# Maxima of attention scores: part of the score tiles copied to SBUF by ScalarE beside the projections, 472 units there in place of 365, and VectorE's work on them reordered

### What is the reference?

```python
qkv = jnp.einsum('btc,cd->btd', x, W_attn) + b_attn
q, k, v = heads(split(qkv))                    # x: (4, 4096, 1024), 16 heads of 64
att = jnp.einsum('bhqd,bhkd->bhqk', q, k) * 64 ** -0.5
att = jnp.where(causal, att, -inf)
att = softmax(att)                             # needs the maximum of every row of scores
y = jnp.einsum('bhqk,bhkd->bhqd', att, v)
```

### Which lines change?

The first phase now takes 472 units of the maxima (pairs 0 to 4 in full and the first three query groups of pair 5), three per projection, and the attention phase the other 168, at most one per step and in the second half of it. In the first phase the units use three PSUM tiles in turn (`px` as well), and the projections two single banks in place of four. Of the 8, 6, 4 or 2 units of a query tile (a "slot"), those marked E in `KINDS` are copied by ScalarE from PSUM to SBUF in bf16 (six buffers in memory that is idle then); those marked P are read from the bank by VectorE, with an elementwise maximum into a bf16 tile `top`. VectorE folds the copies into `top` later, with an elementwise maximum in SBUF, and reduces `top` once at the end of the slot. In the attention phase the units are reduced as before. TensorE attends to the first half of a step's weights now behind the first half of the next step's scores, and to the second behind the second. The load `spread(1)` comes later, since two of its tiles serve as buffers.

```diff
--- before.py
+++ after.py
@@ -274,11 +274,11 @@
             units = []
             for g in (range(NG) if p else reversed(range(NG))):
                 for sl in range(4):
-                    for side in range(2):
-                        for ci in range(4 - g):
+                    for ci in range(4 - g):
+                        for side in range(2):
                             lo = side * TC + (4 * g + sl) * 128 + ci * 512
                             n = min(512, (side + 1) * TC - lo)
-                            units.append((g, sl, side * (4 - g) + ci, side, ci, lo, n))
+                            units.append((g, sl, 2 * ci + side, side, ci, lo, n))
             return units
 
         units_of = [max_units(p) for p in range(NP)]
@@ -298,7 +298,7 @@
 
 
 
-            order, done, credit = [], 0, 0
+            order, done, credit, end = [], 0, 0, 5 * 80 + 32 + 24 + 16
             for x, unit in enumerate(projections):
                 while unit[1] >= 4 and maxima[done][1] <= unit[1] - 4:
                     order.append(maxima[done])
@@ -306,17 +306,19 @@
                 if x == len(projections) - 12:
                     order.append(("nm", 0, 0))
                 order.append(unit)
-                credit = min(credit + 9, 12)
-                while credit >= 4 and projections.index(needs(*maxima[done][1:])) < x:
+                credit = min(credit + 3, 4)
+                while credit >= 1 and done < end and projections.index(needs(*maxima[done][1:])) < x:
                     order.append(maxima[done])
                     done += 1
-                    credit -= 4
+                    credit -= 1
+            while done < end:
+                order.append(maxima[done])
+                done += 1
             return order, done
 
         first, early = phase_one()
 
         def beside():
-
 
 
             rows_at = {(0, 5): (0, 1), (1, 5): (0, 2), (2, 4): (0, 3), (2, 6): (1, 0)}
@@ -325,11 +327,7 @@
                 q, m = rows_at.get((g, i), (0, 0))
                 if (g, i) in rows_at and p + q < NP:
                     table[k][1].append(("nm", p + q, m))
-                elif i and done < len(maxima):
-                    table[k][1].append(maxima[done])
-                    done += 1
-                if (g, i) in ((0, 7), (0, 9), (0, 11), (0, 12), (1, 7), (1, 8)) and done < len(maxima):
-                    table[k][0].append(table[k][1].pop())
+                elif i < 13 - 4 * g and done < len(maxima):
                     table[k][1].append(maxima[done])
                     done += 1
                 if (p, g, i) == (NP - 1, 2, 6):
@@ -337,15 +335,55 @@
             assert done == len(maxima)
             return table
 
+        KINDS = {8: "EPEPEEPE", 6: "EPEEPE", 4: "EPEP", 2: "EP"}
+
+        def through_act(p, n):
+
+            g, place = units_of[p][n][0], units_of[p][n][2]
+            return KINDS[8 - 2 * g][place] == "E"
+
+        def vector_order():
+
+
+            order, held = [], []
+            for what, p, n in first:
+                if what == "nm":
+                    order += held + [("nm", p, n)]
+                    held = []
+                if what == "p1":
+                    g, sl, place = units_of[p][n][:3]
+                    if not through_act(p, n):
+                        order += [("banks", p, n)] + held
+                        held = []
+                    elif place:
+                        held.append(("copy", p, n))
+                    if place == 7 - 2 * g:
+                        held.append(("slot", p, g, sl))
+            return order + held
+
+        vector_first = vector_order()
+        taken = [("p1", p, n) for what, p, n in first if what == "p1" and through_act(p, n)]
+        ev = ([gap[:, i * 1024:(i + 1) * 1024] for i in range(4)]
+              + [qh[1][0][:, i * 1024:(i + 1) * 1024] for i in range(2)])
+        top = [qh[1][1][:, i * 1024:(i + 1) * 1024] for i in range(2)]
+
+        def by_head(ap, w):
+            return ap.rearrange("p (h n) -> p h n", h=2)[:, :, 0:w]
+
         units_at = beside()
         rows = [("nm", 0, 0)] + [u for halves in units_at for h in halves for u in h if u[0] == "nm"]
 
-        def attend_at(k):
-
-
-            if k > 1 and steps[k - 1][2] == 0:
+        def attend_at(k, o):
+
+
+            i = steps[k][2]
+            if k == 0 or (i, o) == (1, 0):
                 return []
-            return [k - 2, k - 1] if k > 2 and steps[k - 2][2] == 0 else [k - 1] if k else []
+            if i in (1, 2):
+                first = k - i
+                return {(1, 1): [(first, 0)], (2, 0): [(first, 1), (first + 1, 0)],
+                        (2, 1): [(first + 1, 1)]}[(i, o)]
+            return [(k - 1, o)]
 
         SH0 = [("s", i) for i in range(4)]
         EX = [("x", i) for i in range(NBLK)]
@@ -365,7 +403,8 @@
         def rank3(ap, n):
             return ap.rearrange("p (t e) -> p t e", e=n)
 
-        SINGLE = [4, 5, 6, 7]
+        SINGLE = [6, 7]
+        known = [-1]
         uses, owner, slot_of = [0] * 5, [None] * 8, {}
         v_first = {}
         for what, p, c in projections:
@@ -415,9 +454,12 @@
             def max_unit(p, n, ring):
                 g, sl, place, side, ci, lo, w = units_of[p][n]
                 s0 = (4 * g + sl) * 128
-                if n == 0 or needs(p, n) != needs(p, n - 1):
+                made = projections.index(needs(p, n))
+                if made > known[0]:
                     e.wait_ge(act.sem, act.at(*needs(p, n)))
-                x = X[slot(("p1", p, n), (dve, ("p1", p, n)), ring)]
+                    known[0] = made
+                reader = (act, ("ev", p, n)) if len(ring) > 1 and through_act(p, n) else (dve, ("p1", p, n))
+                x = X[slot(("p1", p, n), reader, ring)]
                 half = lambda t, h: t[h * 64:(h + 1) * 64]
                 for h in range(2):
                     i = mm(x[:, h * 512:h * 512 + w], half(qT[p % 4], h)[:, s0:s0 + 128],
@@ -489,17 +531,17 @@
             e.wait_ge(d_msk.sem, d_msk.at("all"))
             for what, p, n in first:
                 if what == "p1":
-                    max_unit(p, n, [0, 1])
+                    max_unit(p, n, [0, 1, 2])
                 elif what == "nm":
-                    nm_unit(p, n, [0, 1])
+                    nm_unit(p, n, [0, 1, 2])
                 else:
                     project(what, p, n)
             e.wait_ge(act.sem, act.at(*projections[-1]))
             for k, (p, g, i) in enumerate(steps):
                 for o in range(2):
                     score(p, g, i, o)
-                    for u in attend_at(k):
-                        attend(u, o)
+                    for u in attend_at(k, o):
+                        attend(*u)
                     for what, q, n in units_at[k][o]:
                         if what == "p1":
                             max_unit(q, n, [2])
@@ -678,6 +720,16 @@
                                      bias=ball[:, col:col + 1])
                 i.then_inc(act.sem, act.step(what, p, c))
 
+            def take(p, n):
+
+
+                x, w, r = X[slot_of[("p1", p, n)]], units_of[p][n][6], taken.index(("p1", p, n))
+                e.wait_ge(pe.sem, pe.at("p1", p, n))
+                if r >= 6:
+                    e.wait_ge(dve.sem, dve.at("ev", *taken[r - 6][1:]))
+                e.activation(by_head(ev[r % 6], w), by_head(x[:], w), AF.Copy
+                             ).then_inc(act.sem, act.step("ev", p, n))
+
             def log_sum(p, g):
                 e.wait_ge(pool.sem, pool.at("l", p, g))
                 r = rl[(p * NG + g) % 2]
@@ -693,6 +745,8 @@
             for what, p, n in first:
                 if what in ("k", "q", "v"):
                     project(what, p, n)
+                elif what == "p1" and through_act(p, n):
+                    take(p, n)
             for i in range(4):
                 e.wait_ge(d_vs[i].sem, d_vs[i].at(len(v_order) - 4 + i))
             for k, (p, g, i) in enumerate(steps):
@@ -789,6 +843,47 @@
                                  axis=AX).then_inc(dve.sem, dve.step("mxs", p, g))
                     e.wait_ge(dve.sem, dve.at("mxs", p, g))
 
+            behind = {}
+
+            def top_of(p, g, sl):
+
+                if sl % 2 in behind:
+                    e.wait_ge(dve.sem, dve.at(*behind[sl % 2]))
+                return top[sl % 2]
+
+            def from_banks(p, n):
+
+
+                g, sl, place, side, ci, lo, w = units_of[p][n]
+                t = top_of(p, g, sl)
+                other = t
+                e.wait_ge(pe.sem, pe.at("p1", p, n))
+                if place == 1:
+                    e.wait_ge(act.sem, act.at("ev", p, n - 1))
+                    other = ev[taken.index(("p1", p, n - 1)) % 6]
+                e.tensor_max(by_head(t, w), by_head(X[slot_of[("p1", p, n)]][:], w), by_head(other, w)
+                             ).then_inc(dve.sem, dve.step("p1", p, n))
+                if place == 1:
```

(42 more changed lines are left out.)

### Where does the old version spend its time?

One profiled execution on the slowest core, in us unless ns is written; L12 is line 12 of the kernel. 1 busy time (PEld: TensorE's weight loads), 2 busy tenths in 40 slices (PEclk: granted clock), 3 DMA queues, 4 the chain that ended last, 5 costly groups with the idle time before them and its releaser, 6 DMA issues.

```text
span 2399.7 us, 40698 instructions; the slowest of 8 cores (2389.5 to 2399.7 us)
## 1 busy us (share of the span) xinstructions
PE 2088.1 (87%) x15062; PEld 1169.7 (49%) x15062; DVE 1135.0 (47%) x1367; ACT 956.9 (40%) x1520; POOL 368.4 (15%) x458
## 2 busy tenths in 40 slices
PE   4983887868888888888889899999999999999977
PEld 2652443424333343333344346666666666666644
DVE  5373778787566656656653465211111111111274
ACT  1320221102777777777779452222222222222222
POOL 2010000000000100010001000133333333333140
PEclk9997998869999999999999999999999999999989
DMA  9439563428658868759669710325554552511633
GB/s 153 100 87 186 109 126 98 80 53 183 115 116 115 132 110 120 123 80 150 123 89 193 172 60 35 103 74 176 176 176 131 179 175 79 176 36 36 193 106 141
DMA packets 74268, 291.71 MB, mean 122 GB/s; under 512 B 26641, under 2 KB 26929, under 8 KB 57442
## 3 DMA queue, kind: packets, MB, share of 16 engines
q0 software_dynamic: 42720, 180.50, 39.9%
q1 hardware_dynamic: 31362, 108.62, 14.6%
HBM read 453.54 MB, written 129.50 MB: 243 GB/s over the span
## 4 chain that ended last, share of the span: by engine, by line
PE 71%; DVE 12%; issue 7%; DMA 4%; ACT 4%; POOL 0%; SPq 0%; DVEq 0%; ACTq 0%; POOLq 0%
PE pst L638 17%; PE px L617 17%; DVE mx L782 9%; PE pst L464 7%; PE py L483 7%; PE px L411 4%; PE px L423 3%; ACT att L704 3%; PE py L411 3%; PE pst L423 3%; PE pst L522 2%; DMA q_rows<-qT 2%; PE px L406 2%; PE py L406 2%; DMA v_rows<-vst 1%
## 5 line engine op out<-in xcount | busy, mean ns | idle before, releaser
L704 ACT ACTIVATE att<-pst 128x1024 bf16<-128x1024 f32 (+3 forms) x640 | 552.7, 894 | 162.1 <-PE pst L468 79.4
L756 ACT ACTIVATE hT<-px,b 128x256 bf16<-128x256 f32 x496 | 207.8, 471 | 665.5 <-PE px L617 412.9
L638 PE MATMUL pst<-wbuf,hT 128*128 128x512 bf16 x1984 | 447.3, 380 | 16.5 <-DVE xo L1122 16.4
L782 DVE TENSOR_REDUCE mx<-pst 128x2 f32<-128x1024 f32 (+3 forms) x365 | 373.0, 1068 | 176.7 <-PE pst L429 91.3
L782 DVE TENSOR_REDUCE mx<-px 128x2 f32<-128x1024 f32 (+3 forms) x275 | 289.3, 1052 | 245.6 <-PE px L423 130.0
L464 PE MATMUL pst<-qh,kh 128*128 128x512 bf16 (+3 forms) x1280 | 341.8, 349 | 41.0 <-ACT att L704 37.5
L617 PE MATMUL px<-xg,wbuf 128*128 128x256 bf16 x2944 | 325.4, 273 | 23.6 <-DVE xg L1009 23.1
L1009 DVE CAST xg<-py 128x512 bf16<-128x512 f32 x92 | 63.6, 692 | 571.6 <-PE py L597 571.6
L483 PE MATMUL py<-att,va 128*128 128x512 bf16 (+3 forms) x1280 | 330.4, 348 | 0.7 <-ACT att L704 0.7
L617 PEld LDWEIGHTS px<-xg,wbuf 128*128 128x128 bf16 x2944 | 286.3, 98 | 60.6 <-issue 27.8
L638 PEld LDWEIGHTS pst<-wbuf,hT 128*128 128x128 bf16 x1984 | 191.4, 98 | 230.0 <-issue 20.4
(11 more groups left out here) (187 smaller groups left out, 1731.4 us busy)
## 6 DMA issues: line engine op xcount, KB each, us to landing
ffn_w<-ffn_w POOLq DMA_DIRECT2D x72, 1024.0 KB, 14.8
v_rows<-vst SPq DMA_DIRECT2D x64, 256.0 KB, 8.7
va<-v_rows SPq DMA_DIRECT2D x8, 2048.0 KB, 30.2
wbuf<-ffn_w SPq DMA_DIRECT2D x16, 1024.0 KB, 6.7
y_rows<-yst SPq DMA_DIRECT2D x46, 256.0 KB
k_rows<-kT SPq DMA_DIRECT2D x8, 1024.0 KB, 12.5
kh<-k_rows SPq DMA_DIRECT2D x16, 512.0 KB, 7.7
xo<-x_own SPq DMA_DIRECT2D x16, 512.0 KB, 19.0
```

Of the source, the lines that this page charges most:

```text
L638: x = mm(pst[a][:, dc * 512:(dc + 1) * 512], hT[:, hc * 256 + a * 128:hc * 256 + (a + 1) * 128], wbuf[:, col:col + 512], start=(hc == 0), ...
L704: e.activation(att[k % 4][:, o * 1024:(o + 1) * 1024].rearrange("p (h n) -> p h n", h=2)[:, :, 0:n], X[o][:].rearrange("p (h n) -> p h n", ...
L756: x = e.activation(hT[:, hc * 256:(hc + 1) * 256], ps[hp % 2][:, o * 256:(o + 1) * 256], AF.Gelu, bias=b1[:, col:col + 1])
L782: e.reduce_max(mx[:, o:o + 2], x[:].rearrange("p (h n) -> p h n", h=2)[:, :, 0:w], axis=AX).then_inc(dve.sem, dve.step("p1", p, n))
```

### What were the times without the change?

| quantity | value |
|---|---|
| time, median of 3 | 2396.95 us (2396.74 to 2397.89) |
| the profiled execution's own time | 2401.55 us |
| its span on the slowest core | 2399.7 us (the eight cores: 2389.5 to 2399.7) |
| granted TensorE clock, mean per core | 0.96 of full speed |
| busy: PE, DVE, ACT, POOL | 2088.1, 1135.0, 956.9, 368.4 us |
| share of the chain of waits: PE, DVE, ACT, issue, DMA | 71%, 12%, 4%, 7%, 4% |

### What was predicted before the run?

It took the attention phase as bound by TensorE and ScalarE alternating, and the first phase as TensorE's work against its waits for VectorE: 2397 - 43 + 0 = 2354 us, range 2328 to 2386.

### Faster or slower?

Run time went down by 3.9%.

The changed kernel takes 2306.57 us against 2397.42 us before, a ratio of 0.9614 (95% interval 0.9595 to 0.9633), so 3.9% or 91 us less. That is in the forecast direction, but twice the forecast gain of 43 us, and outside the range of 2328 to 2386 us.

What follows compares the result with a forecast made beforehand.

Steps and rivals of the forecast that it cites:

- one price for every unit: Attention phase: each unit of the maxima costs TensorE 0.3 to 0.45 us; 107 fewer at 0.4 us save about 43 us.
- nothing from the first: First phase: added TensorE products and shorter waits for VectorE balance, about even, entered as 0 us in the sum.
- 53 us of added TensorE work: First phase: 107 more units, about 0.5 us each with the mask products, add about 53 us of TensorE time.
- 50 to 60 us less waiting for VectorE: First phase: TensorE's 85.8 us wait for VectorE shrinks by 50 to 60 us, through ScalarE's bank-freeing and a third tile.
- the wait behind a value tile: First phase: TensorE's 35.6 us wait behind a value store was to stay.
- 25 us more for 472 units: First phase: VectorE's work grows some 25 us over that for 365 units, if 16-bit SBUF operations run at about half cost.
- slot figures: First phase: VectorE's slot of eight units goes from about 9 us to an estimated 7 us.
- The strongest rival: First phase: full-cost, serial SBUF maxima add 90 us or more to VectorE, giving about 2440 us; chance of slower 0.08.

### Why was the prediction right in direction and wrong in size?

**What the change gained, and where.** A unit here is one product of 128 queries with up to 512 keys for a pair of heads, from whose PSUM tile the row maxima are taken; a step has two halves, and each half gives ScalarE one score tile to exponentiate. The change moved 107 of the 275 units of the attention phase into the first phase and let ScalarE copy part of the tiles there. The kernel went from 2397.4 to 2306.6 us. Of the 94 us between the two profiled spans, 83.3 us fell in the attention phase, 7.7 us in the first phase and 3.1 us behind them; by the medians of the cores it is 83.8 us in the attention phase and 12.9 us in the first. The attention phase lost exactly the time that ScalarE had waited for TensorE's scores, 162.1 us before and 78.8 us after.

**The step that failed: one price for every unit.** The prediction forecast 43 us from the attention phase and nothing from the first. It took 0.4 us per unit of the maxima from two whole windows of exponentials (1.18 us a half-step with 0.49 units, 1.04 us with few) and multiplied it by the 107 units that leave the attention phase. As an average over all units 0.4 us was sound: between the kernel before, with 275 units there and 745.4 us, and the changed kernel with only 9 left, 626.6 us, lie 118.8 us for 266 units, 0.45 us each. But the change does not remove average units. Those that it left cost 0.22 us each (35.0 us when 159 of the 168 were left out), and the net 107 that went were worth 83.8 / 107 = 0.78 us each.

**The main cause: six units per pair that stood in the first half of a step, next to the unit of its second half.** With these 43 units alone left out of the kernel before, its attention phase went from 745.4 to 690.1 us, by 55.3 us or 1.29 us per unit; with 41 such units put back into the changed kernel, in place of ones in the early steps and with the same number in all, its attention phase went from 661.6 to 704.8 us, by 43.2 us. The two agree once the unit's own 0.22 us is counted, which the first saves and the second doesn't, and they put between half (43.2) and two thirds (55.3) of the attention phase's 83.8 us on this one thing.

The mechanism can be read in the kernel before. All units of this phase pass through one PSUM tile, `px`. TensorE in a doubled stretch (start us, duration, what, with the wait in front in brackets):

```profile
843.70 0.34 PE L423 MATMUL px<-kT,qT 64*128 64x384 bf16 x2
843.97 0.61 PE L464 MATMUL pst<-qh,kh 128*128 128x512 bf16 x2
844.41 0.59 PE L483 MATMUL py<-att,va 128*128 128x512 bf16 x2
845.25 0.39 PE L423 MATMUL px<-kT,qT 64*128 64x512 bf16 x2 [0.24 <-DVE mx L782]
845.47 0.29 PE L429 MATMUL px<-msk 64*128 64x128 bf16 x4
845.69 0.60 PE L464 MATMUL pst<-qh,kh 128*128 128x512 bf16 x2
846.13 0.59 PE L483 MATMUL py<-att,va 128*128 128x512 bf16 x2
847.23 0.28 PE L423 MATMUL px<-kT,qT 64*128 64x256 bf16 x2 [0.51 <-DVE mx L782]
847.45 0.61 PE L464 MATMUL pst<-qh,kh 128*128 128x512 bf16 x2
```

VectorE, and then ScalarE, in the same stretch:

```profile
845.86 1.23 DVE L782 TENSOR_REDUCE mx<-px 128x2 f32<-128x1024 f32 x1 [0.76 <-PE px L429]
847.62 0.69 DVE L782 TENSOR_REDUCE mx<-px 128x2 f32<-128x512 f32 x1 [0.54 <-PE px L423]
```

```profile
844.73 1.02 ACT L704 ACTIVATE att<-pst 128x1024 bf16<-128x1024 f32 x1 [0.17 <-PE pst L464]
846.39 1.02 ACT L704 ACTIVATE att<-pst 128x1024 bf16<-128x1024 f32 x1 [0.64 <-PE pst L464]
848.32 1.02 ACT L704 ACTIVATE att<-pst 128x1024 bf16<-128x1024 f32 x1 [0.91 <-PE pst L468]
```

The unit at 845.25 is reduced from 845.86 to 847.09, and only then can the next one start, at 847.23: one turn of `px` takes 1.98 us. A half-step without a unit lasts 0.95 us. The unit that waits stands in front of the next score product in TensorE's fixed order, so that score starts at 847.45, 1.76 us after the one before it, and ScalarE waits 0.91 us with nothing to do. The wait that the profile puts on TensorE is only 0.51 us of the 0.90 us by which this interval exceeds one without a unit (0.86 us, from the score at 841.88 to the one at 842.74); the rest is the unit's own time on TensorE. The same two parts make up the whole effect: over the attention phase TensorE's waits for the reductions of `px` were 34.7 us, and 4.7 us with the 43 units left out, while its busy time fell from 656.1 to 631.5 us. With the 41 units put back the waits went from 1.0 to 29.8 us. No run gave the second unit a tile of its own, so how much of its 1.05 to 1.29 us such a tile would save stays an estimate: about the waits, 0.7 us (30.0 us over 43 units). With one unit per step, `px` has a whole step of 2.16 us for its turn of up to 1.98 us, and the cost falls to 0.25 us. The prediction had seen none of this, because it asked how many units leave, and not where in the diff's schedule the leaving ones had stood.

**The rest of the attention phase.** The change also empties the narrow last three steps of each query group, which had 77 units. There ScalarE's exponentials are short (0.38 us for 256 columns), and a step of 1.65 us or less is again shorter than a turn of `px`. With 72 units put back there the attention phase took 683.3 us instead of 661.6 us, 0.30 us each on top of a full step's price; TensorE's waits for `px` rose from 1.0 to 13.8 us, and late reductions also held back VectorE's copy that frees the attend products' tile, for which TensorE then waited 4.0 us. The new order of the attend products (weights times values) at a group's start, which the prediction left out, is worth 3.6 us: with the old order alone the phase took 665.2 us. From the kernel before without its 43 first-half units (690.1 us) to the changed kernel (661.6 us) lie the other 28.5 us: 3.6 us for the attend order, and about 25 us for the 77 narrow units gone, less 13 more in full steps. The order of the units within a query tile changed too, and no run shows it alone.

**The first phase: about even as forecast, by terms of which half were wrong.** The prediction set 53 us of added TensorE work against 50 to 60 us less waiting for VectorE. Neither came, and that the sum of the phase was near is luck. On the slowest cores TensorE's busy time rose by only 18 us (446.0 to 463.9). The 53 us were 107 times 0.5 us, from the recorded durations of single products, which overlap; two full units in a row start 0.22 us apart:

```profile
504.98 0.38 PE L465 MATMUL pst<-kT,qT 64*128 64x512 bf16 x2
505.20 0.38 PE L465 MATMUL px<-kT,qT 64*128 64x512 bf16 x2
```

Counted from the trace only up to the start of the next product, the units took 136.4 us of TensorE's time before and 159.6 us after, 0.22 us for each one added; the share at the lower clock was about the same, 71 and 73 us. TensorE's wait for VectorE fell by 5 us (85.8 to 80.6). What went instead was the wait behind a value tile, 35.6 us on the slowest core and 31 to 36 us on all eight, which the prediction had said would stay; with no copies it came to 0 to 14 us, so the copies did not remove it, and what did stays open. Where ScalarE still waited for such a store, the first phase ended later: at 593.0 us on the core with the longest wait (11.6 us), at 576.5 and 577.4 us on the two cores with none over 5 us.

The wait for VectorE stayed because the new order leaves a tail: at three units per projection, 95 units are still to come when the last projection is issued. Up to there the wait had fallen by half, to 41.9 us; the other 38.7 us stand in the tail. The whole tail in the changed kernel, and a window inside it:

```profile
504.80:593.00 88.20, 48.24 (x308) 17.96 (x306) 80.52 (x96) 49.31 (x58) 0.00 (x0) 0.53 0.06 23
540.00:580.00 40.00, 22.51 (x134) 8.40 (x134) 36.10 (x45) 26.00 (x29) 0.00 (x0) 0.50 0.00 1
```

In the inner window VectorE is busy 36.10 of 40 us, TensorE 22.51 us at a granted clock of 0.50, the DMA engines not at all.

**The size of VectorE's work was right.** The prediction had 25 us more for 472 units, if the 16-bit maxima in SBUF ran at about half the cost of a bank read; it was 19 us (405.7 to 424.7), with 692 against 1219 ns. Its slot figures alone, 9 and 7 us for eight units, would give only about 2 us more, and it doesn't say where the 25 come from; a slot of eight now takes 7.6 us by these durations, against 9.8, and shorter slots save less. By the Trainium skill, page "VectorE: DVE Perf Modes", section "What auto-detection actually checks", a two-source operation takes its doubled rate if every tensor is 16-bit and is read or written with step 1; the trace agrees, 692 ns with three bf16 operands and 1219 ns with one operand in fp32 from PSUM.

**The strongest rival, that each fold runs at full cost and waits for the one before it, did not happen.** The cost was 692 ns, and though each fold does wait for the one before it, such a wait lasted 0.2 us at most: 7.4 us in all from fold to fold and 13.5 us from a bank read to a fold. What the copies prevent was also smaller than thought. With the 107 units moved but every unit reduced by VectorE from its bank, the first phase ended 23 us later (607.0 against 583.9 us) and the kernel took 2333 us, 0.968 of the time before. So ScalarE's copies, which give the change its name, bring a sixth (15 us, by the ratios) to a quarter (23 us, by the first phase) of the gain; the emptier attention phase brings 84 us, of which the added units alone would take back 10 us in the first phase.

### What carries over to other kernels?

A filler job has no single price. Before multiplying a mean cost by the number removed, list which ones go, and read the time between two steps of the bounding chain at their places, with none, one and two fillers beside it. A job that passes through a single buffer needs its full turn (here product, handover, reduction, handover: 1.98 us for a full unit) between two of its kind; if the schedule allows less, it stops whatever stands behind it in the same engine's order. And more work on an engine in a phase costs little as long as the order spreads it into that engine's idle time (93 us more for VectorE, 10 us more for the phase).

### What did the runs show of the hardware?

VectorE's reduction along the free axis gains nothing from bf16 operands in SBUF: 1216 ns for 128x1024 bf16 against 1219 ns for 128x1024 fp32 from PSUM. The Trainium skill, page "VectorE: DVE Perf Modes", section "The perf-mode tier table (the rule you actually need)", lists the reduction as having a single rate, and the trace agrees. The three kinds of step are therefore worth 1219, 692 and 1216 ns, and folding copies pays only because one reduction serves a whole slot.

TensorE's granted clock fell to its lower level (0.50, that is 1.2 of 2.4 GHz) in the tail of the first phase. In the changed kernel the product of a unit, a pair of 64x512 matmuls, went from 0.39 us at 507 us to 0.61 us at 511 us, after waits of 1.30, 1.88 and 1.50 us for VectorE stood between the units:

```profile
506.88 0.39 PE L465 MATMUL pst<-kT,qT 64*128 64x512 bf16 x2 [1.30 <-DVE qh L864]
509.53 0.34 PE L465 MATMUL px<-kT,qT 64*128 64x384 bf16 x2 [1.88 <-DVE qh L864]
511.53 0.61 PE L465 MATMUL pst<-kT,qT 64*128 64x512 bf16 x2 [1.50 <-DVE qh L864]
```

In the tail it costs little, since VectorE is the busier one (80.52 of 88.20 us); no run kept the clock up to show how little. It reaches a little beyond: from 593 to 600 us, with the first exponentials, the granted clock was 0.54, and a pair of score products took 1.01 us where it takes 0.59 us at the higher level.
